# Loading the first unit in two pieces instead of four

### Which function is being tuned?

```
def _gn(v, G=32, eps=1e-5):          # v: (32, 384, 56, 56) float32
    g = v.reshape(B_, G, C_ // G, H_, W_)
    m = jnp.mean(g, axis=(2, 3, 4), keepdims=True)
    s = jnp.var(g, axis=(2, 3, 4), keepdims=True)
    return ((g - m) / jnp.sqrt(s + eps)).reshape(v.shape)

x_cat = jnp.concatenate([x, x[:, :, :-1, :]], axis=2)
out = jax.lax.conv_general_dilated(x_cat, weight, window_strides=(1, 1), padding='VALID',
    dimension_numbers=('NCHW', 'OIHW', 'NCHW'), feature_group_count=384)   # weight: (384, 1, 56, 1)
out = out + bias[None, :, None, None]
# x + out, the convolution being taken of _gn(x)
```

### Which lines change?

Unit 0 is loaded in two pieces of 128 rows of 10752 bytes, where it was four of 5376. There are two semaphores for it instead of four, and VectorE's statistics wait at the first and the ninth of unit 0, where they waited at the first, fifth, ninth and thirteenth. All else stays, the order of the bytes too.

```
-FIRST_PARTS = 4
+FIRST_PARTS = 2
 PART = UNIT // FIRST_PARTS
```

### What does the profiler show before the change?

One profiled execution on the slowest core, in us unless ns is written; L12 is line 12 of the kernel. 1 busy time (PEld: TensorE's weight loads), 2 busy tenths in 40 slices (PEclk: granted clock), 3 DMA queues, 4 the chain that ended last, 5 costly groups with the idle time before them and its releaser, 6 DMA issues.

```text
span 130.8 us, 1261 instructions; the slowest of 8 cores (127.1 to 130.8 us)
## 1 busy us (share of the span) xinstructions
PE 100.7 (77%) x284; PEld 76.2 (58%) x284; DVE 96.7 (74%) x227; ACT 70.2 (54%) x122; POOL 74.5 (57%) x142
## 2 busy tenths in 40 slices
PE   0039991699979479999999999999999999990000
PEld 0024351598866235787886888878877888870000
DVE  0005788699998767999979999989799999872000
ACT  3105934169269696693599996993980380010000
POOL 0000016569979695878976999996997760030000
PEclk9999999999995555999999999999999999999555
DMA  4999999999999999998889999999999999999731
GB/s 113 270 293 331 308 362 339 345 345 338 332 339 335 309 276 399 322 378 339 214 286 421 359 326 270 332 335 388 412 336 345 322 299 326 299 316 306 229 125 64
DMA packets 4947, 40.48 MB, mean 310 GB/s; under 512 B 716, under 2 KB 828, under 8 KB 1564
## 3 DMA queue, kind: packets, MB, share of 16 engines
q1 hardware_dynamic: 3328, 27.53, 61.4%
q10 hardware_dynamic: 1612, 12.88, 31.8%
HBM read 21.13 MB, written 19.27 MB: 309 GB/s over the span
## 4 chain that ended last, share of the span: by engine, by line
PE 63%; DMA 16%; issue 4%; POOL 3%; DVE 3%; ACT 2%; ACTq 0%; POOLq 0%
PE conv L664 53%; DMA xt<-x_wide 10%; PE conv L632 7%; DMA xn<-shifted_taps 6%; DVE st L477 2%; PE p_mean L638 1%; ACT taps L578 1%; PE p_var L647 1%; POOL xn L436 1%; DVE xt L513 1%; POOL xt L443 1%; PE p_var L646 1%; ACTq L598 0%; POOL dev L411 0%; ACT kept L587 0%
## 5 line engine op out<-in xcount | busy, mean ns | idle before, releaser
L664 PE MATMUL conv<-xn,taps 112*112 112x448 f32 (+1 forms) x216 | 86.3, 553 | 4.4 <-ACT kept L587 3.4
L664 PEld LDWEIGHTS conv<-xn,taps 112*112 112x112 f32 x216 | 64.0, 316 | 18.7 <-ACT kept L587 5.2
L477 DVE BATCH_NORM_STATS2 st<-xt 112x6 f32<-112x336 f32 x128 | 55.6, 494 | 4.6 <-DMA xt<-x_wide 3.4
L443 POOL TENSOR_TENSOR xt<-xt,kept 112x448 f32<-112x448 f32 (+1 forms) x47 | 42.9, 935 | 11.5 <-ACT kept L587 10.0
L571 ACT ACTIVATE xn<-xt,shift,rstd 112x672 f32<-112x672 f32 x43 | 39.0, 947 | 7.3 <-POOL shift L426 6.3
L513 DVE SCALAR_TENSOR_TENSOR xt<-conv,bias_and_sides,xt 112x448 f32<-112x448 f32 (+1 forms) x61 | 38.8, 659 | 2.4 <-PE conv L664 1.4
L587 ACT ACTIVATE kept<-conv,bias_and_sides 112x448 f32<-112x448 f32 (+1 forms) x47 | 24.3, 551 | 11.7 <-PE conv L664 11.1
L436 POOL TENSOR_SCALAR xn<-xt,rstd,shift 112x672 f32<-112x672 f32 x19 | 17.0, 902 | 0.5
L632 PE MATMUL conv<-xn 56*112 56x384 f32 x14 | 9.6, 861 | 8.7 <-DMA xn<-shifted_taps 8.7
L409 POOL TENSOR_TENSOR dev<-st,nmean 112x32 f32<-112x32 f32 (+1 forms) x9 | 2.2, 239 | 19.4 <-ACT nmean L557 19.4
L578 ACT ACTIVATE taps<-conv,bias_and_sides 112x384 f32<-112x384 f32 x12 | 6.1, 585 | 9.2 <-DMA bias_and_sides<-columns 7.6
(11 more groups left out here) (21 smaller groups left out, 22.8 us busy)
## 6 DMA issues: line engine op xcount, KB each, us to landing
out<-xt SPq DMA_DIRECT2D x15, 1176.0 KB, 13.3
xt<-x_rest ACTq DMA_DIRECT2D x6, 1176.0 KB, 16.7
xt<-x_wide SPq DMA_DIRECT2D x4, 1344.0 KB, 20.3
xt<-x_wide ACTq DMA_DIRECT2D x4, 1344.0 KB, 11.9
xt<-x_wide SPq DMA_DIRECT2D x4, 672.0 KB, 8.8
out<-xt SPq DMA_DIRECT2D x1, 784.0 KB, 7.4
out<-xt SPq DMA_DIRECT2D x1, 392.0 KB, 11.7
xn<-shifted_taps ACTq DMA_DIRECT2D x1, 84.0 KB
```

What stands on the lines that cost most here:

```text
L443: nc.gpsimd.tensor_tensor(cell, cell, kept_of(i, c), ALU.add).then_inc(pool_added, 1)
L477: ins = nc.vector.bn_stats(st[:, j, (b - STEPS[j][1]) * STATS_PER_BATCH + s, :], cell)
L664: nc.tensor.matmul(bank(i, c), taps[:, u // PER_GROUP, :, c], xn_cell(i, c), start=True, stop=True).then_inc(conv_ready, 1)
```

### How fast was the old version?

| | before |
|---|---|
| time, median of 3 | 134.56 us (133.48 to 135.04) |
| profiled execution | 132.55 us |
| its span, slowest core | 130.8 us |
| PE busy | 100.7 us, 77% |
| DVE busy | 96.7 us, 74% |
| POOL busy | 74.5 us, 57% |
| ACT busy | 70.2 us, 54% |
| moved by DMA | 40.48 MB, mean 310 GB/s |
| granted TensorE clock, slowest core | 0.909 |

### Faster or slower?

Run time went up by 0.75%.

Over 20 runs the changed kernel took 134.55 us (132.70 to 137.53), the kernel before 133.94 us (132.21 to 137.05), in runs on the same chips. The ratio is 1.0075, 95% interval 1.004 to 1.011: slower by 1.0 us, less than half of the 2.1 us forecast. The medians here are of all runs, but each ratio in this document compares only the runs in which none of the chip's two groups of four cores lagged behind the other, which is why a ratio can differ from that of the medians.

A forecast was written before the change was run, and what follows sets the result against it. The prediction took DMA packets delaying the columns to bound the start, TensorE being the limit only from about 46 us. A delay of 4.5 us less 2.4 absorbed gave 2.1 us more: 136.6 us, range 133.9 to 140.3.

The forecast's parts named there:

- small packets pay for large ones: First microseconds, 16 shared DMA engines: small packets alternate with unit 0's doubled ones, 12.4 x 1.4 x 0.26 us, 4.5 us more.
- Sharing by bytes: Rival at the DMA engines: they share by bytes, so small rows keep their pace, nothing on the path moves; time 134.5 us.
- the pieces of unit 0 are off the path: Start of the kernel: unit 0's pieces end no wait; the first eight statistics run on without one.
- nobody waits for what SyncE's two spared issues free: SyncE's queue at the start: two issues are removed, about 0.4 us each, and nobody waits for what they free.
- The delay of the start, 4.5 us: Start: taps land some 4 us later, columns some 4.5 us; first convolution moves from 25.1 us to nearly 30.
- about half is absorbed: From 25 to 60 us TensorE idles 4.4 us, partly awaiting loads that full engines bring as early; 2.4 us absorbed.
- Slower by over 1%: Whole-kernel time: the outcome case of the changed kernel being over 1% slower, chance 0.64.

### Why was the prediction right in its mechanism and wrong in its size?

The main cause of the loss of 0.75%: the rows of unit 0 are packets twice as large, and the small rows of the columns must pass between them on the same 16 engines, so that VectorE and ScalarE get the columns 3.4 us later (11.52 to 14.96 us, medians of eight cores) and the first convolution starts 2.0 us later (25.66 to 27.69 us). With two issues and the old packets of 5376 bytes the columns came at 11.06 us and the kernel took 0.9949 of the time before; with four issues (each half cut into rows 0 to 63 and 64 to 127) and packets of 10752 bytes they came at 14.40 us and it took 1.0102. In both runs the columns and the time went with the size of the packets and not with the number of issues. How the late start turns into time at the end is not shown.

- **That small packets pay for large ones: right.** The forecast was that the small rows alternate with the large ones and pay for their size. From 6 to 10 us there was one small packet for each 0.40 us of an engine's time beside rows of 5376 bytes, for each 0.74 us beside 10752 and, with unit 0 in one piece, for each 1.33 us beside 21504, at 48 small packets to 48 large (one core of each run). Sharing by bytes, the forecast's rival, is ruled out by that. The Trainium skill, "DMA: Bandwidth & Descriptors", section "Queues, rings and completion order", says that each engine takes turns between the queues that have work for it, a whole packet at a time. The trace agrees, with one row as a packet: from 8 to 10 us, with unit 0 in one piece, the large and the small packets were equal in number within two on each of the eight cores (22 to 28 and 22 to 30). The 9 to 17 descriptors that the Trainium skill calls typical of a packet, in the same section, are not what these counts show. With SyncE's loads held back until the columns had landed, the small inputs were there by 4.9 us, so their landing at 11.5 us was not latency of their own.
- **That the pieces of unit 0 are off the path: right.** The first eight statistics wait for no load before or after; they begin when the averaging constants are made, 0.6 us after the columns.
- **That nobody waits for what SyncE's two spared issues free: not shown.** They freed 1.17 us of SyncE (2.05 to 0.88), 0.6 us each and not 0.4. With two issues and the old packets of 5376 bytes the first convolution came 1.0 us sooner than in the kernel before, and the time was 0.9949 of it; whether the two issues did that, or the other layout, with which less of x moved at first (2.51 MB by 12 us instead of 2.73) and the small rows moved ahead of the large ones, was not separated. Beside that run, which has as many issues, the changed kernel had the columns 3.9 us and the first convolution 3.0 us later, and took 1.3% more time (1.0075 / 0.9949).
- **The delay of the start, 4.5 us: this step failed.** The prediction took the taps 4 us later, the columns 4.5 us, and moved the first convolution from 25.1 us to nearly 30. Measured were 1.3, 3.4 and 2.0 us. Two terms were mis-sized and a third left out. The taps are early in their queue: by 6 us 71 small packets had passed, nearly the 80 of the kernel before (medians), so only the rest of their way was slower. With large packets in four issues, where the small rows got their start before the large ones, the taps even came at 7.92 us, earlier than before the change. For the columns the alternation thinned out, from 1.4 large packets for a small one to 1.2 (104 beside 87 from 6 to 10 us), and they had slack besides, which the prediction did not subtract. In the median the mean's matmul starts 7.9 us after the taps (TensorE's first 12 matmuls, on the taps, come first) or 4.4 us after the columns (constants, statistics, their sum), whichever is later. Before: 9.36 + 7.9 = 17.3 and 11.52 + 4.4 = 15.9, so the taps ruled and the columns had 1.4 us to spare. After: 10.68 + 7.9 = 18.6 and 14.96 + 4.4 = 19.4, and the columns rule. The delay is 3.4 - 1.4 = 2.0 us. The same two sums give the start with one piece (21.3 and 21.9; measured 21.83) and with unit 0 in four pieces cut by rows (15.8 and 18.8; measured 18.77). The slack stood in the trace before: the sum of the statistics was ready at 15.5 us on core 7, and TensorE took it up at 16.66.
- **That about half is absorbed: right in share, not in its reason.** 2.4 of 4.5 us were forecast, 1.0 of 2.0 measured. The prediction held that the DMA engines, full throughout, would bring the loads as early as before. They didn't: by 40 us 11.54 MB had moved where 12.22 had (medians of the cores), since ScalarE issues its loads behind the late start and, on four of the eight cores, the engines ran dry near 30 us (share 0.73 to 0.80 from 25 to 32 us). Nothing was won back by 40 us; 0.4 us was by 61 us, 0.7 by 80, and 1.0 at the end. What won it back was not tried, so that the share came out right is luck.
- **How the other half reaches the end is open.** With the first half of unit 3 issued by SyncE behind unit 2, instead of by ScalarE, the dry spell was gone; the two halves then took 1.0104 of the time of the kernel before and the four quarters 1.0051, with overlapping intervals: neither "the dry spell is the whole loss" nor "it is no part of it" is ruled out. Unit 0 in four pieces cut by rows lost 1.0% with no such spell (share 0.97 to 1.00 from 25 to 32 us), but with a slower stream from the first microsecond. Nor does the start alone give the time: it moved by -1.0, +2.0, +1.5, +4.5 and -1.9 us (short packets in two issues, the change, large packets in four issues, one piece, small inputs first), and the time by -0.5, +0.75, +1.0, +1.4 and +2.0%.
- **The forecast time.** 136.6 us, 2.1 us over before; measured 1.0 us over. "Slower by over 1%" was given 0.64, and it came out slower by 0.75%.

### What carries over to other kernels?

Before making a load's rows longer, look at what else is in flight: here the small inputs of another queue paid for each large packet that they passed. If a chain starts from such inputs, try the first bulk load in short rows. Two issues can have short packets too, when the rows are laid out in DRAM so that a piece is two runs. And when two inputs meet in one operation, work out both sums to it and subtract the slack of the one that isn't last. Without it the forecast here came out at 4.5 us where 2.0 were measured. An earlier start is not yet an earlier end: holding the large stream back until the small rows had landed started the first convolution 1.9 us sooner here and still cost 1.96%, with the statistics waiting for x and TensorE at a lower granted clock (0.91 against 0.94).

### What did the runs show of the hardware that was not expected?

- A DMA of 64 rows is not cheaper to issue than one of 128: four of them took SyncE 2.44 us, four of 128 rows 2.05 us, two of 128 rows 0.88 us, and two of 128 rows of two runs each 1.27 us. With the 64-row pieces only 2.16 MB had moved by 12 us where 2.75 had with the two halves. Why the stream is slower was not tried.
- Which queue moves first differs between kernels that issue at nearly the same times: no small packet had moved by 2 us in the changed kernel, and 50 had in the run with two issues and packets of 5376 bytes. Why was not tried.
- Small packets that precede the crowd pass quickly: with nothing beside them all three small inputs, 268 packets with those that end each DMA, were through by 4.9 us; the same columns needed until 17.5 us beside packets of 21504 bytes.
